# Two of five attention tiles per column block as three float32r products of split operands

### What does this kernel compute?

```python
# layer 1
h  = item_feat @ W_item.T + b_item
x1 = layernorm(x + relu(adj @ h + x @ W_user.T + b_user))
# layer 2: graph attention
Wh = x1 @ W
e  = leaky_relu(Wh @ a[:128] + (Wh @ a[128:]).T, 0.2)
attention = softmax(where(adj > 0, e, NEG_INF), axis=1)
out = layernorm(x1 + elu(attention @ Wh))
```

### What does the change do?

Thirty of the tiles, those at chunks 1 and 13 of the fifteen blocks 4 to 18, are computed from split operands. One chunk after the weights are made, ScalarE rounds the rows and the weights to float32r; two chunks after, VectorE subtracts for the low parts; three chunks after, TensorE makes three float32r products for each of the three column ranges (512, 512 and 226 wide) in place of one in float32. The split operands have one buffer each.

```diff
--- before.py
+++ after.py
@@ -142,6 +142,8 @@
 
 
 SLOTS, L2_REST = layer2_slots()
+SPLIT_TILES = [b for g, b in SLOTS.items() if chunk(g)[0] < NB - 1 and chunk(g)[1] in (1, 13)]
+HI_AFTER, LO_AFTER, ATTEND_AFTER = 1, 2, 3
 
 PAIRS = -(-STEPS // 2)
 RIGHT_SLOTS = {**{place(FIRST, NCH - 1) + 3 * j: j for j in range(FIRST_TILES // 2)},
@@ -171,6 +173,10 @@
         adj_hi = sb("adj_hi", [P, SPLIT, SUB * IB], F32R)
         adj_lo = sb("adj_lo", [P, SPLIT, SUB * IB], F32R)
         prob = sb("prob", [P, PROBS, OWN_PAD])
+        prob_hi = sb("prob_hi", [P, OWN_ROWS], F32R)
+        prob_lo = sb("prob_lo", [P, OWN_ROWS], F32R)
+        right_hi = sb("right_hi", [P, D], F32R)
+        right_lo = sb("right_lo", [P, D], F32R)
         h_sum = prob[:, :, :].rearrange("p b w -> p (b w)")[:, 0:H_SUMS * CH * D].rearrange("p (b w) -> p b w", b=H_SUMS)
         s_diag = prob[:, 0, :]
         area_f = sb("area_f", [P, OWN_PAD])
@@ -274,6 +280,10 @@
         right_made = sem("right_made")
         mask_unpacked = sem("mask_unpacked")
         weights_made = sem("weights_made")
+        right_hi_made = sem("right_hi_made")
+        right_lo_made = sem("right_lo_made")
+        weights_hi_made = sem("weights_hi_made")
+        weights_lo_made = sem("weights_lo_made")
         step_contracted = sem("step_contracted")
         columns_summed = sem("columns_summed")
         x1_sum_product = sem("x1_sum_product")
@@ -539,6 +549,19 @@
                 if b < STEPS - 1:
                     mm.then_inc(step_contracted, 1)
 
+            def attend_split(b):
+                n_split = SPLIT_TILES.index(b)
+                pe.wait_ge(right_lo_made, n_split + 1)
+                pe.wait_ge(weights_hi_made, n_split + 1)
+                for n, (lo, w) in enumerate(L2_COLS):
+                    nc.tensor.matmul(acc2[n][:, 0:w], right_hi[:, :], prob_hi[:, lo:lo + w], start=b == 0, stop=False)
+                for n, (lo, w) in enumerate(L2_COLS):
+                    nc.tensor.matmul(acc2[n][:, 0:w], right_lo[:, :], prob_hi[:, lo:lo + w], start=False, stop=False)
+                pe.wait_ge(weights_lo_made, n_split + 1)
+                for n, (lo, w) in enumerate(L2_COLS):
+                    mm = nc.tensor.matmul(acc2[n][:, 0:w], right_hi[:, :], prob_lo[:, lo:lo + w], start=False, stop=False)
+                mm.then_inc(step_contracted, 1)
+
             pe.wait_ge(first_weights_loaded, 16 * 2)
             for g in range(H_LEAD):
                 h_group(g)
@@ -557,8 +580,10 @@
                     z_rows(k - 1)
                 if k == FIRST and c == 16:
                     spread_scores()
-                if g in SLOTS:
+                if g in SLOTS and SLOTS[g] not in SPLIT_TILES:
                     attend(SLOTS[g])
+                if SLOTS.get(g - ATTEND_AFTER) in SPLIT_TILES:
+                    attend_split(SLOTS[g - ATTEND_AFTER])
             attend(L2_REST)
             z_rows(NB - 1)
             for b in range(L2_REST + 1, STEPS):
@@ -754,6 +779,15 @@
                 nc.vector.scalar_tensor_tensor(out=prob[:, b % PROBS, 0:OWN_ROWS], in0=f_row[:, 0:OWN_ROWS], scalar=c_col[:, b:b + 1],
                                                in1=unpacked[:, b % PROBS, :].bitcast(U8)[:, 0:OWN_ROWS],
                                                op0=ALU.max, op1=ALU.mult).then_inc(weights_made, 1)
+
+            def weights_low(b):
+                n_split = SPLIT_TILES.index(b)
+                dve.wait_ge(right_hi_made, n_split + 1)
+                if n_split > 0:
+                    dve.wait_ge(step_contracted, SPLIT_TILES[n_split - 1] + 1)
+                nc.vector.tensor_tensor(right_lo[:, :], x1[:, b % RING, :], right_hi[:, :].bitcast(F32), ALU.subtract).then_inc(right_lo_made, 1)
+                dve.wait_ge(weights_hi_made, n_split + 1)
+                nc.vector.tensor_tensor(prob_lo[:, :], prob[:, b % PROBS, 0:OWN_ROWS], prob_hi[:, :].bitcast(F32), ALU.subtract).then_inc(weights_lo_made, 1)
 
             def empty_rows():
 
@@ -809,6 +843,8 @@
                         ab_columns(batch_of(k - 1))
                 if g in SLOTS:
                     weigh(SLOTS[g])
+                if SLOTS.get(g - LO_AFTER) in SPLIT_TILES:
+                    weights_low(SLOTS[g - LO_AFTER])
                 if g >= CHUNKS - 2:
                     weigh(L2_REST + g - (CHUNKS - 2))
             k = NB - 1
@@ -974,6 +1010,15 @@
                 for b in range(lo, hi):
                     nc.scalar.activation(x1[:, b % RING, 0:D - 1], x1[:, b % RING, 0:D - 1], ACT.Copy, scale=ab_col[:, b:b + 1])
                 nc.scalar.copy(x1[:, lo % RING:lo % RING + hi - lo, D - 1:D], ab_col[:, lo:hi, None]).then_inc(right_made, 1)
+
+            def weights_high(b):
+                n_split = SPLIT_TILES.index(b)
+                act.wait_ge(right_made, b // 2 + 1)
+                if n_split > 0:
+                    act.wait_ge(step_contracted, SPLIT_TILES[n_split - 1] + 1)
+                nc.scalar.copy(right_hi[:, :], x1[:, b % RING, :]).then_inc(right_hi_made, 1)
+                act.wait_ge(weights_made, b + 1)
+                nc.scalar.copy(prob_hi[:, :], prob[:, b % PROBS, 0:OWN_ROWS]).then_inc(weights_hi_made, 1)
 
             act.wait_ge(constants_made, 3)
 
@@ -1011,6 +1056,8 @@
                         columns(batch_of(k - 1))
                 if g in RIGHT_SLOTS:
                     right_factors(RIGHT_SLOTS[g])
+                if SLOTS.get(g - HI_AFTER) in SPLIT_TILES:
+                    weights_high(SLOTS[g - HI_AFTER])
             k = NB - 1
             relu(k)
             deviation(batch_of(k))
```

### What does the profiler show before the change?

One profiled execution on the slowest core, in us unless ns is written; L12 is line 12 of the kernel. 1 busy time (PEld: TensorE's weight loads), 2 busy tenths in 40 slices (PEclk: granted clock), 3 DMA queues, 4 the chain that ended last, 5 costly groups with the idle time before them and its releaser, 6 DMA issues.

```text
span 1353.9 us, 16110 instructions; the slowest of 8 cores (1345.7 to 1353.9 us)
## 1 busy us (share of the span) xinstructions
PE 1310.9 (97%) x5509; PEld 993.1 (73%) x5509; DVE 1160.3 (86%) x1463; ACT 995.9 (74%) x1214; POOL 101.5 (7%) x127
## 2 busy tenths in 40 slices
PE   6999999999999999999999999999999999999995
PEld 4666665767777777777777777777777777777773
DVE  3888888888888888888888889888889898988886
ACT  4988998687776767677767676768676777677664
POOL 1111110030010101010101010101010101010000
PEclk9999999999999999999999999999999999999998
DMA  8999999999999999999999999999999999999850
GB/s 247 323 329 329 326 321 308 332 300 329 316 325 310 324 311 328 311 330 309 326 310 326 313 325 316 315 336 316 332 314 329 320 337 317 339 322 341 259 192 19
DMA packets 65745, 416.80 MB, mean 308 GB/s; under 512 B 7454, under 2 KB 9600, under 8 KB 19456
## 3 DMA queue, kind: packets, MB, share of 16 engines
q1 hardware_dynamic: 65664, 415.78, 94.5%
HBM read 415.11 MB, written 0.64 MB: 307 GB/s over the span
## 4 chain that ended last, share of the span: by engine, by line
PE 71%; DMA 13%; ACT 6%; DVE 4%; issue 4%; SPq 1%; DVEq 0%; ACTq 0%
PE bank L483 19%; PE bank L488 19%; PE bank L484 19%; DMA area_r<-in_adj 13%; PE bank L535 12%; ACT adj_hi L905 3%; DVE adj_lo L605 2%; ACT mask_out L912 2%; PE bank L519 1%; DVE prob L754 1%; PE bank L507 1%; SPq L352 0%; ACT area_x L948 0%; PE bank L574 0%; ACT h_hi L894 0%
## 5 line engine op out<-in xcount | busy, mean ns | idle before, releaser
L605 DVE TENSOR_TENSOR adj_lo<-area_r,adj_hi 128x1024 fp32r<-128x1024 f32 (+2 forms) x780 | 903.7, 1190 | 158.4 <-ACT adj_hi L905 138.6
L905 ACT CAST adj_hi<-area_r 128x1024 fp32r<-128x1024 f32 (+2 forms) x800 | 770.9, 990 | 319.4 <-PE bank L488 229.6
L483 PE MATMUL bank<-adj_hi,h_hi 128*128 128x512 f32 (+1 forms) x1503 | 617.2, 412 | 5.1 <-ACT adj_hi L905 5.1
L484 PE MATMUL bank<-adj_hi,h_lo 128*128 128x512 f32 (+1 forms) x1503 | 578.1, 386 | 0.0
L488 PE MATMUL bank<-adj_lo,h_hi 128*128 128x512 f32 (+1 forms) x1503 | 466.6, 389 | 4.3 <-DVE adj_lo L605 3.1
L483 PEld LDWEIGHTS bank<-adj_hi,h_hi 128*128 128x128 f32 x1503 | 283.2, 188 | 82.4 <-ACT adj_hi L905 19.2
L488 PEld LDWEIGHTS bank<-adj_lo,h_hi 128*128 128x128 f32 x1503 | 276.7, 188 | 78.0 <-DVE adj_lo L605 25.0
L484 PEld LDWEIGHTS bank<-adj_hi,h_lo 128*128 128x128 f32 x1503 | 283.4, 189 | 64.0 <-issue 12.4
L535 PE MATMUL bank<-prob,area_x 128*128 128x512 f32 (+2 forms) x474 | 181.4, 519 | 7.3 <-DVE prob L754 7.0
L535 PEld LDWEIGHTS bank<-prob,area_x 128*128 128x128 f32 (+1 forms) x474 | 87.2, 190 | 97.1 <-issue 92.0
L439 POOL TENSOR_TENSOR x_acc<-x_acc,area_x 128x128 f32<-128x128 f32 (+1 forms) x79 | 71.7, 907 | 1046.1 <-ACT area_x L948 1019.5
(11 more groups left out here) (87 smaller groups left out, 333.2 us busy)
## 6 DMA issues: line engine op xcount, KB each, us to landing
area_r<-in_adj SPq DMA_DIRECT2D x361, 1024.0 KB, 8.4
area_r<-in_adj SPq DMA_DIRECT2D x19, 768.0 KB, 7.8
area_r<-in_adj_end SPq DMA_DIRECT2D x19, 544.0 KB, 4.9
area_x<-in_item_t SPq DMA_DIRECT2D x19, 256.0 KB, 10.6
x_t<-in_x_t SPq DMA_DIRECT2D x19, 256.0 KB, 9.0
area_r<-in_adj_end SPq DMA_DIRECT2D x1, 408.0 KB, 4.4
out<-area_r SPq DMA_DIRECT2D x1, 320.0 KB
out<-area_r SPq DMA_DIRECT2D x1, 256.0 KB
```

The source lines that it names most:

```text
L483: nc.tensor.matmul(acc, h_hi[:, t, :], mine, start=t == 0 and not has_whole_step(g), stop=False)
L484: nc.tensor.matmul(acc, h_lo[:, t, :], mine, start=False, stop=False)
L605: nc.vector.tensor_tensor(low[rows, b, 0:n], raw[rows, g % RAW, lo:lo + n], adj_hi[rows, b, 0:n].bitcast(F32), ALU.subtract).then_inc(lo_m ...
L905: nc.scalar.copy(adj_hi[:, b, 0:n], raw[:, g % RAW, lo:lo + n]).then_inc(hi_made, 1)
```

### How long did it take before?

| what | value |
|---|---|
| time, median of 3 executions | 1357.3 us (1354.93 to 1357.89) |
| profiled execution, its own time | 1355.65 us |
| its span, first to last instruction of the slowest core | 1353.9 us |
| spans of the eight cores | 1345.7 to 1353.9 us |
| TensorE, matmuls (PE) | 1310.9 us, 97% of the span |
| TensorE, weight loads (PEld, overlap the matmuls) | 993.1 us, 73% |
| VectorE (DVE) | 1160.3 us, 86% |
| ScalarE (ACT) | 995.9 us, 74% |
| GpSimd (POOL) | 101.5 us, 7% |
| read from HBM per core | 415.11 MB, 307 GB/s over the span |
| mean granted TensorE clock of that core | 0.993 of full speed |

### What did the forecast say?

The prediction took TensorE to bound the touched stage, busy 65.99 of 66 us. From 1357.3 us it took off 10.5 for shorter tiles and added 25 for TensorE's waits: 1372 us, slower, range 1348 to 1388.

### What happened to the run time?

The kernel now needs 1.9% more time.

The changed kernel takes 1382.8 us (median of 4 executions, 1381.1 to 1383.5); the kernel before, run beside it, takes 1356.1 us. The ratio is 1.019 (95% interval 1.0178 to 1.0202): 26.7 us slower.

What follows compares the result with a forecast made beforehand.

Steps and rivals of the forecast that it cites:

- What bounds the stage: Fifteen middle blocks: TensorE bounds the kernel, busy 65.99 of 66 us; VectorE is busy 58.12, ScalarE 47.29, DMA engines 98%.
- What the shorter tiles save: TensorE's thirty split tiles: 1.75 us each in place of 2.1 in fp32, saving 0.35 a tile, 10.5 us in all.
- What is added: Per split tile: VectorE's 1250-column subtraction 1.5 us, about 1.8 with the small one; ScalarE's copy 1.3, about 1.5 in all.
- The order of the work: Tile three chunks later: VectorE first spends 1.9 + 1.8 us, near column chunk 3 also a residual, recovering only 0.3 a chunk.
- The size of the lead: VectorE's low parts, finished by 707.19 us, second used by TensorE at 710.65, about 1.05 us of row products between: 2.4 us.
- The size of the waits: TensorE at the split tiles: stands 0.5 to 1.5 us per tile, likeliest 0.85, about 25 us over thirty.
- The way to the other side: VectorE's lead absorbs both extra jobs, with some 8 us idle a block; no wait, whole saving stays: 1347 us; chance faster 0.22.

### Why was the prediction right in direction, and too small in one term?

The prediction said 1372 us, slower, in 1348 to 1388; the kernel takes 1382.8 us. Main cause of the slower time: VectorE's subtraction of the low weights (1.45 us, thirty times) stands ahead of low parts of the adjacency matrix that TensorE needs, at a point where TensorE's own tile has been moved behind it. With that subtraction left out, all else kept, the kernel was 0.34% above the kernel before in place of 1.9%.

Below, a block is 20 chunks of the matrix, and the steady blocks are 5 to 11, with five tiles each. VectorE's lead is the time from the end of a low part to the product that uses it.

- **What bounds the stage.** TensorE was said to be full, VectorE and ScalarE not. Right: any wait of TensorE shows whole in the steady block, 65.94 us before, 67.23 after. With only half of each chunk loaded it was still 67.20.
- **What the shorter tiles save.** It was put at 0.35 us a tile, from 2.1 us in float32 and 1.75 split, 10.5 us in all. Right in size: nine products of a split tile hold TensorE 1.74 us, and with the low subtraction left out a steady block, with two split tiles, ran 0.29 us faster than before the change. The Trainium skill, "FP8 and Floating Point Precision", section "TensorE Precision Notes", has true FP32 go through the array four times. The trace is near that: here 512 columns start 0.43 us apart in each of two recorded halves of a float32 product, and 0.227 us apart in float32r, a factor of 3.8. Three products in place of one saved 17% of a tile (2.1 to 1.74 us).
- **What is added.** VectorE's subtraction was put at 1.5 us and measured 1.45; ScalarE's copy at 1.3 us and measured 1.24. The Trainium skill, "VectorE: DVE Perf Modes", section "The TRN2 errata — SBUF-src ops pay a fixed extra latency per instruction", gives (N + 151) / 0.96 ns for a float32 addition of two tensors, 1459 ns by estimate for 1250 columns; the trace agrees, with 1453 ns for the subtraction.
- **The order of the work.** The step that decides was that weights and subtraction together, about 3.7 us, outlast VectorE's lead when TensorE's tile no longer stands between them. Right, and the experiments isolate it: the splitting work with TensorE's tiles at their old place left the steady blocks at 66.02 us, the later place without the work gave 66.28, both together, with the tiles even 0.35 us shorter, 67.23.
- **The size of the lead.** It was put at 2.4 us, read at chunk 5, which has no split tile. At chunks 1 and 13, which have them, it was 1.5 us before the change, while at chunks 4, 8, 9 and 12 it was 2.5 us (means over blocks 5 to 11 and all cores, from the ends and starts in the trace). For one chunk 1 of the kernel before, VectorE ends the second low part at 695.20 us, and TensorE uses it at 696.74:

```profile
692.84 2.36 DVE L605 TENSOR_TENSOR adj_lo<-area_r,adj_hi 128x1024 fp32r<-128x1024 f32 x2 [0.19 <-ACT adj_hi L905]
...
696.74 0.62 PE L488 MATMUL bank<-adj_lo,h_hi 128*128 128x512 f32 x2
```

- **The size of the waits.** This is the term that was mis-sized: 0.85 us a split tile, 25 us. Measured: 26.7 us of loss plus 10.5 us of saving, 37 us, or 1.24 a tile. In a steady block the tile at chunk 1 costs 1.17 us and the one at chunk 13 costs 0.10; with the saving of 0.35 that is 1.5 and 0.45 us of waits, 1.0 on average. The difference of 1.07 us is near the residual of 0.69 us, which VectorE makes ahead of the first tile's subtraction, and the product of user rows, 0.46 us of TensorE's own ahead of the second tile; these two were not tested apart.
- **What the sum left out.** The last seven of the fifteen blocks have four tiles, not five; TensorE passes them in 63.8 us at best, and a window there has the DMA engines 99% busy at 328 GB/s. Waits there are made longer by late loads: with loads halved, on another chip, these blocks fell from 66.18 to 65.10 us, by estimate 5 us of the loss. The prediction had no term for loads, since it looked at the steady stage only. By the same estimate the 11.7 us between the predicted loss of 15 and the measured one of 26.7 are 4.4 from longer waits in blocks like the steady ones (15 x 0.29), 4.8 from late loads, 0.8 from block 4 and 1.7 from outside. ScalarE's copies, which the prediction priced but gave no wait, are worth 0.4%, shared among these.
- **The way to the other side.** The 8 us of idle time that VectorE has in a block were to absorb the added work. They did, where TensorE's tile stood before it; with the tile behind it they did not, though VectorE was still idle for 6.5 of 67 us.

What stays open: with the tiles at chunk 13 alone split, the kernel was 5.1 us slower, about 3 more than its blocks account for, and with the splitting work alone 6.9 us slower, where its blocks show 3.5 (981.8 us in blocks 4 to 18 against 978.3).

### What carries over to other kernels?

Ask of helper work on an engine that feeds the bound engine not how much idle time it has, but how far it runs ahead at that point of its queue, and what the bound engine does between two helper jobs that gives the lead back. The lead differs from place to place: here it was 2.5 us at some chunks and 1.5 at those that mattered. If a change moves the bound engine's own work behind the helper's second job, both jobs must fit into one lead. Read such waits from distances between starts, chunk by chunk: here they showed 1.4 us at a single chunk, where TensorE's busy share over the whole kernel only fell from 97 to 95%.

### What did the runs show of the hardware?

With all eight cores reading, the stream of 1 MB chunks reached 328 GB/s a core at a DMA share of 0.99 in a late window of the kernel before. In the changed kernel the DMA engines were busy 97% for 313 GB/s, and with rows of half the length still 61% for 159 GB/s: half the bytes took more than half the busy share. The granted clock stayed 1.00, the 2.4 GHz level, in every window shown, also where TensorE stood idle for a microsecond each time.
